# Two-layer AdaLN transformer: prologue work and feed-forward weight quantization moved into the first attention's block

## What was changed

The block that loads x and the identity, the call of `modulation` for layer 0 and both blocks of feed-forward weights are gone. Their work stands in attention 0's block. The loads of the start are issued at once, from two queues, each group with its own semaphore; x comes as the first sequence and the rest. The modulation's columns for attention 0 are made first; scale, gates and shift for the later parts are computed on 8 partitions (one per sequence) and spread to 128 partitions by four "G" jobs in steps -4 to -1, each of two matmuls with a selecting matrix. The split and swap of the attention weights on VectorE stands behind the first layer norm, and only the first K job waits for it. `FL` loads both layers' feed-forward weights at step 61 into an arena that the query weights and rotary tiles no longer need; `FQ` runs the ten quantizing operations of each layer, five per step, in steps 62 to 65; the two `FT` jobs of a layer transpose and copy, layer 0's in step 65 and layer 1's in step 66, the last. Two fills of constants move from VectorE to GpSimd. `ffn` gets the finished weights.

```diff
+        if s == -6:
+            slots[4].append(("WS",))
+        if -4 <= s < 0:
+            slots[7].append(("G", s + 4))
+        if s == PAIRS * B - 3:
+            slots[7].append(("FL",))
+        if PAIRS * B - 2 <= s < PAIRS * B + 2:
+            for n in range(5):
+                f, k = divmod((s - (PAIRS * B - 2)) * 5 + n, 10)
+                slots[n + 2].append(("FQ", f, k))
+        if s >= PAIRS * B + 1:
+            f = s - (PAIRS * B + 1)
+            slots[7].extend([("FT", f, 0), ("FT", f, 1)])
...
+        arena = sb("arena", [128, 9 * L])
+        rcs = arena[:, 0:4 * L].rearrange("p (r s l) -> p r s l", r=2, s=2)
+        wq_hi = arena[:, 4 * L:6 * L].bitcast(FP16).rearrange("p (s n) -> p s n", s=2)
+        wq_lo = arena[:, 6 * L:8 * L].bitcast(FP16).rearrange("p (s n) -> p s n", s=2)
+        hT = arena[:, 8 * L:9 * L]
+        f_w, f_r, f_m = [], arena[:, 2 * FW:3 * FW], arena[:, 3 * FW:4 * FW]
+        for f in range(2):
+            f_w.append(arena[:, f * FW:(f + 1) * FW])
...
-            for dst, src in ((wq, dram["wq"]), (wk, dram["wk"]), (wv, dram["wv"]),
-                             (wo[:], dram["wo"].rearrange("(j p) n -> p j n", p=128)),
-                             (cossin[:, 0, :], dram["cos"]), (cossin[:, 1, :], dram["sin"])):
-                sp.dma_start(dst, src).then_inc(loaded, 16)
+            x_in = dram["x"].rearrange("b (t p) d -> p (b t) d", p=128)
+            for dst, src in ((c_sb, dram["c"]), (wmod, dram["wmod"]), (ident[:], dram["ident"])):
+                sp.dma_start(dst, src).then_inc(ld_mod, 16)
+            sp.dma_start(x_sb[:, 0:QT, :], x_in[:, 0:QT, :]).then_inc(ld_x0, 16)
+            for dst, src in ((cossin[:, 0, :], dram["cos"]), (cossin[:, 1, :], dram["sin"])):
+                sp.dma_start(dst, src).then_inc(ld_rope, 16)
+            sp.dma_start(x_sb[:, QT:TILES, :], x_in[:, QT:TILES, :]).then_inc(ld_rest, 16)
+            sp.dma_start(wo[:], dram["wo"].rearrange("(j p) n -> p j n", p=128)).then_inc(ld_rest, 16)
...
+                elif kind == "FL":
+                    t.ropes(rope_sum, len(rope), 1)
+                    t.jobs(full, job[("A", B * PAIRS - 1)], 1)
+                    for f, names in enumerate(dram["ffn"]):
+                        for a, name in enumerate(names[0:2]):
+                            sp.dma_start(f_w[f][:, 3 * a * D:(3 * a + 2) * D].rearrange("p (t k) -> p t k", k=D),
+                                         name[0:256, :].rearrange("(t p) k -> p t k", p=128)).then_inc(ld_f, 16)
+                            sp.dma_start(f_w[f][0:96, (3 * a + 2) * D:(3 * a + 3) * D],
+                                         name[256:INNER, :]).then_inc(ld_f, 16)
+                        sp.dma_start(f_w[f][:, 6 * D:FW], names[2]).then_inc(ld_f, 16)
...
-            pe.wait_ge(loaded, 96)
+            pe.wait_ge(silu_ok, 1)
+            nc.tensor.transpose(ps_o[:, 0, 0:B], s_sb, ident[0:B, 0:B]).then_inc(tr_ok, 1)
+            pe.wait_ge(ct_ok, 1)
+            for j in range(2):
+                last = nc.tensor.matmul(ps_o[:, 1, j * B:(j + 1) * B], wmod[:, j * D:(j + 1) * D], cT,
+                                        start=True, stop=True)
+            last.then_inc(mt_ok, 1)
+            nc.tensor.matmul(ps_s[0:B, 0, :], cT, wmod[:, 2 * D:6 * D], start=True, stop=True).then_inc(m8_full, 1)
             pe.wait_ge(ready, 5)
-            pe.wait_ge(swapped, 1)
...
+                    if it == ("K", 0, 0):
+                        pe.wait_ge(swapped, 1)
...
+                elif kind == "G":
+                    pe.wait_ge(mod8_ok, 1)
+                    pe.wait_ge(chosen_ok, 1)
+                    for u in range(2):
+                        last = nc.tensor.matmul(ps_m[:, n % 2, u, :], chosen[:, 2 * it[1] + u, :],
+                                                mod8.rearrange("p k d -> p (k d)"), start=True, stop=True)
+                elif kind == "FT":
+                    f, part = it[1:]
+                    pe.wait_ge(f_quant, f + 1)
+                    for k, (k0, rows) in enumerate(K_TILES):
+                        if part == 0:
+                            for a in range(2):
+                                last = nc.tensor.transpose(ps_m[:, n % 2, a, k0:k0 + rows],
+                                                           f_w[f][0:rows, (3 * a + k) * D:(3 * a + k + 1) * D],
+                                                           ident[0:rows, 0:rows])
+                        else:
+                            last = nc.tensor.transpose(bank[0:rows, k * D:(k + 1) * D],
+                                                       f_w[f][:, 6 * D + k0:6 * D + k0 + rows], ident[:])
...
-            act.wait_ge(loaded, 96)
+            for dst, src in ((wk, dram["wk"]), (wv, dram["wv"]), (wq, dram["wq"])):
+                act.dma_start(dst, src).then_inc(ld_w, 16)
+            act.wait_ge(ld_mod, 48)
+            nc.scalar.activation(e_sb, c_sb, ACT.Exp, scale=-1.0).then_inc(exped, 1)
             nc.scalar.activation(ident16[:], ident[:], ACT.Copy).then_inc(ready, 1)
+            act.wait_ge(ld_w, 48)
...
+                elif kind == "G":
+                    nc.scalar.activation(mod_bc[:, 2 * it[1]:2 * it[1] + 2, :, :].rearrange("p b k d -> p b (k d)"),
+                                         ps_m[:, n % 2, :, :], ACT.Copy).then_inc(free[n % 2], 1)
+                elif kind == "FT":
+                    w_gu, w_dn = ffn_w[it[1]]
+                    if it[2] == 0:
+                        nc.scalar.activation(w_gu[:].rearrange("p (a n) -> p a n", a=2), ps_m[:, n % 2, :, 0:INNER],
+                                             ACT.Copy).then_inc(free[n % 2], 1)
+                    else:
+                        for k, (k0, rows) in enumerate(K_TILES):
+                            last = nc.scalar.activation(w_dn[0:rows, k, :], bank[0:rows, k * D:(k + 1) * D], ACT.Copy)
+                        last.then_inc(free[n % 2], 1)
...
-            nc.vector.memset(k_l1[DH0:DH0 + 1, :, :, :], SHIFT).then_inc(ready, 1)
-            nc.vector.memset(v_hi[:, :, :, :, DH0:DH0 + 1], 1.0).then_inc(ready, 1)
-            dve.wait_ge(loaded, 96)
-            dve.wait_ge(w_hi_done, 3)
...
-            last.then_inc(swapped, 1)
...
+            def link(ins):
+                n_link[0] += 1
+                ins.then_inc(chain, 1)
+                dve.wait_ge(chain, n_link[0])
+
+            dve.wait_ge(exped, 1)
+            link(nc.vector.tensor_scalar(e_sb, e_sb, 1.0, None, ALU.add))
+            link(nc.vector.reciprocal(e_sb, e_sb))
+            nc.vector.tensor_tensor(s_sb, c_sb, e_sb, ALU.mult).then_inc(silu_ok, 1)
+            dve.wait_ge(tr_ok, 1)
+            nc.vector.tensor_copy(cT, ps_o[:, 0, 0:B]).then_inc(ct_ok, 1)
+            dve.wait_ge(mt_ok, 1)
+            nc.vector.tensor_copy(modT[:, 0, :], ps_o[:, 1, 0:B])
+            nc.vector.tensor_scalar(modT[:, 1, :], ps_o[:, 1, B:2 * B], 1.0, None, ALU.add).then_inc(modT_ok, 1)
+            dve.wait_ge(ld_x0, 16)
+
+            def split_weights():
+                dve.wait_ge(w_hi_done, 3)
+                for whole, hi, lo in ((wk, wk_hi[:, 0, :], wk_lo[:, 0, :]), (wv, wv_hi[:], wv_lo[:]),
+                                      (wq, wq_hi[:, 0, :], wq_lo[:, 0, :])):
+                    nc.vector.scalar_tensor_tensor(out=lo, in0=whole, scalar=WSCALE, in1=hi, op0=ALU.mult,
+                                                   op1=ALU.subtract)
+                nc.vector.drain()
+                for w, heads in ((wk_hi, KV0), (wk_lo, KV0), (wq_hi, H0), (wq_lo, H0)):
+                    w4 = (w if heads == H0 else w[:]).rearrange("p s (h a c) -> p s h a c", h=heads, a=2)
+                    for a in range(2):
+                        last = nc.vector.tensor_copy(w4[:, 1, :, a, :], w4[:, 0, :, 1 - a, :])
+                last.then_inc(swapped, 1)
+                dve.wait_ge(m8_full, 1)
+                link(nc.vector.tensor_copy(mod8.rearrange("p k d -> p (k d)"), ps_s[0:B, 0, :]))
+                gates = mod8[:, 0:4:3, :]
+                nc.vector.tensor_scalar(mod8[:, 2, :], mod8[:, 2, :], 1.0, None, ALU.add)
+                nc.vector.tensor_scalar(sgn, gates, 0.0, 2.0, ALU.is_ge, ALU.mult)
+                link(nc.vector.tensor_scalar(mag.bitcast(I32), gates.bitcast(I32), 0x7FFFFFFF, None, ALU.bitwise_and))
+                link(nc.vector.tensor_scalar(mag, mag, 0.25, None, ALU.max))
+                nc.vector.scalar_tensor_tensor(out=gates, in0=sgn, scalar=-1.0, in1=mag, op0=ALU.add,
+                                               op1=ALU.mult).then_inc(mod8_ok, 1)
+
+            def quantize(f, k):
+
+                n = FW // BLK
+                amax, scale, rinv = (f_sc[:, u, :] for u in range(3))
+
+                def blocks(v):
+                    return v.rearrange("p (n k) -> p n k", k=BLK)
+
+                def spread(v):
+                    return v.unsqueeze(2).to_broadcast([128, n, BLK])
+                w = f_w[f]
+                nc.vector.drain()
```

(118 more changed lines are left out.)

## The program it belongs to

```python
mod = (silu(c) @ wmod).reshape(8, 6, 1, 128)          # sa, ca, ga, sb, cb, gb
ga = (2 * (ga >= 0) - 1) * max(|ga|, 0.25)            # gb likewise
h = layernorm(x) * (1 + ca) + sa
x = x + ga * attention(h)       # layer 0: 16 heads of 64, 4 KV heads, rotary; layer 1: 16 heads over the batch
h = layernorm(x) * (1 + cb) + sb
x = x + gb * ffn(h)
# ffn: fp4_linear(silu(fp4_linear(h, w_gate)) * fp4_linear(h, w_up), w_down), inner width 352
# fp4_linear quantizes both operands in blocks of 16:
scale = max(max|block| / 6, 1e-12); q = nearest_of_grid(block / scale) * scale
```

## Where the time went without the edit

| | us |
|---|---|
| median of 3 runs (lowest, highest) | 1547.29 (1547.27, 1548.33) |
| profiled execution: its own time / its span | 1553.07 / 1551.1 |
| first layer-norm statistics of attention 0 begin | 50.6 |
| attention 0: last residual add ends | 876.6 |
| weights 0: first instruction, feed-forward 0's statistics begin | 877.2, 896.2 |
| attention 1: last residual add ends | 1324.1 |
| weights 1: first instruction, feed-forward 1's statistics begin | 1324.7, 1343.7 |
| TensorE busy in 300 to 500 us, of 200 us | 188.4 |
| VectorE busy in 300 to 500 us, of 200 us | 158.0 |

### Profiler output for the unedited kernel

The page is one execution under the profiler, slowest core; times in us unless marked ns, Lnnn a source line. Parts: engine busy times, 40 slices in busy tenths (PEclk is TensorE's granted clock), DMA queues, the critical chain, the costliest instruction groups (busy, mean ns, idle before and its releaser), DMA issues. The chain is left out here.

```text
span 1551.1 us, 29838 instructions
## 1 busy us (share of the span) xinstructions
PE 1149.9 (74%) x10864; PEld 718.6 (46%) x10864; DVE 1105.2 (71%) x1557; ACT 608.0 (39%) x1176; POOL 841.0 (54%) x772
## 2 busy tenths in 40 slices
PE   2388999989999899999999436555448886165554
PEld 1135565645655556556565424333214676133343
DVE  2377978868789588797878458986227775469983
ACT  1134545545455354564546123332124330133331
POOL 0267878869788597987979213331026564023320
PEclk9578999999999899999999858988655898668896
DMA  2221212212121121221211000000000000000001
GB/s 69 74 43 43 43 33 53 43 31 49 34 55 37 24 63 33 53 43 22 63 33 33 15 0 1 0 0 1 14 11 1 1 1 1 14 0 0 1 0 55
DMA packets 48100, 42.17 MB, mean 27 GB/s; under 512 B 7734, under 2 KB 46154, under 8 KB 47946
## 3 DMA queue, kind: packets, MB, share of 16 engines
q1 hardware_dynamic: 47946, 40.14, 11.4%
HBM read 6.42 MB, written 2.10 MB: 5 GB/s over the span
## 5 line engine op out<-in xcount | busy, mean ns | idle before, releaser
L661 POOL TENSOR_TENSOR a_p_lo<-a_probs 128x512 f16<-128x512 f32 x384 | 418.6, 1113 | 29.1 <-ACT a_probs L515 25.3
L515 ACT ACTIVATE a_probs<-a_ps_s 128x512 f32<-128x512 f32 x512 | 304.0, 597 | 327.2 <-PE a_ps_s L447 322.7
L597 DVE TENSOR_REDUCE a_nmx<-a_ps_m 128x2 f32<-128x1024 f32 x256 | 311.0, 1216 | 33.4 <-PE a_ps_m L430 32.6
L463 PE MATMUL a_ps_o<-a_v_hi,a_probs 128*128 128x65 f16 x2048 | 243.0, 196 | 7.6 <-POOL a_p_lo L661 7.6
L464 PE MATMUL a_ps_o<-a_v_lo,a_probs 128*128 128x64 f16 x2048 | 240.3, 194 | 0.0
L465 PE MATMUL a_ps_o<-a_v_hi,a_p_lo 128*128 128x65 f16 x2048 | 240.0, 194 | 0.0
L463 PEld LDWEIGHTS a_ps_o<-a_v_hi,a_probs 128*128 128x128 bf16 x2048 | 189.3, 98 | 79.1 <-issue 48.5
L445 PE MATMUL a_ps_s<-a_qq,a_kk 128*128 128x512 f16 x512 | 198.0, 387 | 10.4 <-issue 6.2
L464 PEld LDWEIGHTS a_ps_o<-a_v_lo,a_probs 128*128 128x128 bf16 x2048 | 191.1, 99 | 25.1 <-issue 1.0
L447 PE MATMUL a_ps_s<-a_qq,a_k_l 65*128 65x512 f16 x512 | 198.6, 388 | 0.0
L465 PEld LDWEIGHTS a_ps_o<-a_v_hi,a_p_lo 128*128 128x128 f16 x2048 | 190.9, 98 | 0.0
(11 more groups left out here) (218 smaller groups left out, 2105.9 us busy)
## 6 DMA issues: line engine op xcount, KB each, us to landing
a_qq<-a_rhi SPq DMA_DIRECT2D x128, 128.0 KB, 2.4
a_qq<-a_rlo SPq DMA_DIRECT2D x128, 64.0 KB, 2.1
a_kk<-a_rhi SPq DMA_DIRECT2D x64, 64.0 KB, 2.0
a_k_l<-a_rlo SPq DMA_DIRECT2D x32, 64.0 KB, 2.0
out_x<-x_sb SPq DMA_DIRECT2D x1, 2048.0 KB, 8.7
a_qq<-a_nmT SPq DMA_DIRECT2D x64, 2.0 KB
m_w<-in_wmod SPq DMA_DIRECT2D x2, 384.0 KB
a_probs<-in_wq SPq DMA_DIRECT2D x1, 512.0 KB, 3.7
```

The costliest lines, as they stand in the source:

```text
L463: nc.tensor.matmul(out, hi, v_hi[:, b % 2, kt, g, 0:65], start=(kt == 0), stop=False)
L515: nc.scalar.activation(probs[:, p % 2, kt, h, :], ps_s[:, i % 2, :], ACT.Exp, scale=DH0 ** -0.5).then_inc(exp_done, 1)
L597: nc.vector.tensor_reduce(nmx[:, p % 2, i:2 * QT:QT], ps_m[:, n % 2, :, :], axis=X, op=ALU.max, negate=True).then_inc(free[n % 2], 1)
L661: nc.gpsimd.tensor_tensor(p_lo[:, p % 2, kt, h, :], pr, pr.bitcast(BF16)[:, 1:2 * L:2], ALU.subtract).then_inc(lo_pool, 1)
```

## Timing with the edit

New time over old: 0.961, so faster.

The changed kernel takes 1486.98 us (median of 4 runs, 1484.65 to 1489.43) against 1547.28 us before: ratio 0.961, 95% interval 0.9593 to 0.9626, 60.3 us less. The profiled execution took 1486.53 us with a span of 1484.7 us. TensorE is busy 78% of the span (74% before), with nearly the same work: 1153.0 us.

A forecast was written before the change was run, and what follows sets the result against it. TensorE, busy 188.4 of 200 us, bounds the untouched long middle; the change acts on three serial stretches where it mostly waits. 39 - 6 + 14 + 19 = 66 us, so 1547.3 - 66 = 1481 us, between 1473 and 1492.

The forecast's parts named there:

- Start: Kernel start: with c and wmod loaded first, exponential near 6 and first statistics near 11 instead of 50.63; 39 us saved.
- The split of the attention weights: Kernel start: the weight split fits behind the layer norm, while the hidden state is transposed.
- Gates in the fill: Pipeline fill: four gate jobs with 16 matmul rows run where TensorE is already busy 18.3 of 24 us; 6 us lost.
- Between attention 1 and feed-forward 1: Second copy of the serial stretch, 1324.7 to 1343.7 us: goes entirely, 19 us saved.
- Between attention 0 and feed-forward 0: Stretch of 19.0 us from memset to statistics: quantizing hidden, transposes and copies cost 5 us; net 14 us saved.
- should be hidden: Quantizing, about 10 us per layer, goes to VectorE steps without row maxima and under the output projection, so costs nothing.
- the transposes: Attention 0's tail: transposes, 1.4 + 0.8 us per layer, and their copies lie on its path around the projection: 5 us.
- The looped steps: Strongest way to end slower: 1.6 us more on each of 48 steps, 77 us, about 1558 us; slower had chance 0.02.

## Looking back

### Why the prediction was right, and where it was not

The measured 1487 us lies in the range of 1473 to 1492; the forecast was 1481, a gain of 66 where 60 was measured.

The main cause of the gain is that three stretches in which the engines worked one after another left the path. With the early loads and the modulation inside attention 0's block, the first statistics begin at 9.93 instead of 50.63 us; with the feed-forward weights made earlier, 20.2 us between attention 1's last add and the next statistics become 1.0 us, and 21.6 us behind attention 0's last residual product become 2.4. Each part was measured alone: the new start took 32.6 us off (1515.16 us), the moved weights 24.5 us (1523.26 us).

**Start, 39 us expected.** Right: 40.7 us. The exponential came at 6.29 us (expected near 6). The split of the attention weights was expected to fit behind the layer norm, and it did: without the gate jobs, the first exponential of the attention came 41.9 us after the statistics, against 41.5 us before.

**Gates in the fill, 6 us expected to be lost.** The gates were to cost this where the pipeline fills. Right, in size and cause: the stretch up to the first residual product grew by 5.3 us, to 169.5, and with the gate jobs left out it was 163.2 us. Kernels with the same start differ by 2 or 3 us here. The median of the sixteen fp32 passes took 1.05 us, where the quickest took 0.59: the granted clock was 0.50 from 30 to 50 us, the lower of the two levels (1.2 of 2.4 GHz), and the passes stood ahead of other work in TensorE's order.

**Between attention 1 and feed-forward 1, 19 us.** The weights of layer 1 leave this boundary entirely. Right: 19.2 us.

**Between attention 0 and feed-forward 0, net 14 us expected.** This is the step that failed. It held that quantizing "should be hidden", as it goes into steps in which VectorE has no row maxima left to make, and that the transposes cost 5 us on the tail. The stretch behind the last product gave the full 19.2 us, but the last interval between residual products (VectorE's multiplications of a sequence's output by its gate) grew by 10.6 us, from 65.8 to 76.4: net 8.6 us. The two costs were the other way round. Without the quantizing operations the interval is 68.8 us, so they cost 7.7 us, and the wait for the loads and the transposes together 3.0 us. Free time on VectorE was counted as a sum over the step; what mattered is that two of eight low halves of the probabilities (what cutting them to 16 bits leaves over) are made there, in order, and TensorE needs them. It stood 5.26 us for one of them, behind four quantizing operations, and 7.7 us in all; without the operations it stood 2.1 us.

Three things make up that loss, and the runs separate them roughly. The attention works on 64 pairs of heads, one after another, and pairs 60 to 63 are the last.

Between the outputs of pairs 60 and 61 it is order: VectorE stood 3.2 us for the loaded weights with a low half behind it, and when the same operations went to the end of the step, 11.28 us became the 7.06 us of before.

Between pairs 61 and 62 it is mostly contention: with reductions of one SBUF input in place of the quantizing operations, in the same order, 11.18 us became 7.22 (6.02 before). Two-input operations on VectorE took up to 2.00 us instead of 1.32, and over both stretches GpSimd's subtraction took 1505 ns on average instead of 1039 (1104 before). The Trainium skill, page "SBUF — State Buffer", section "Who interferes with whom", says that a VectorE instruction with two SBUF inputs contends with a GpSimd instruction that reads SBUF, and a reduction does not; the traces agree. Two inputs are not the whole of it here: an operation with one tensor input, a multiplication and maximum by constants, took 1.40 us instead of 0.74. Which operation cost how much of those 4 us stays open.

The third is TensorE's clock, which the prediction left out. After each of its two waits the granted clock was 0.50 for a while, the lower of the two levels, and in the whole interval 0.96, against 1.00 without the quantizing operations. The same 904 matmuls were busy 67.3 us instead of 64.4: 2.9 of the 7.7 us stand in the trace as slower matmuls, not as waiting. Not every wait had this effect: behind the one wait of 2.1 us that is left without the quantizing operations, the granted clock stayed at 1.00. No run tested the clock by itself.

**The sum.** The four terms as traced are 40.7 - 5.3 + 8.6 + 19.2 = 63.2 us, against the 66 forecast: the boundary behind attention 0 gave 5.4 us less than forecast, the other three 2.6 us more. The looped steps were not disturbed (592.0 us, 1.9 us shorter). With the table's other stretches the traces differ by 66.4 us, the medians by 60.3; 5.8 of those 6.1 us are what the profiled execution of before lay over its median. By medians, too, the miss is with the weights: they gave 24.5 us alone, where 14 + 19 = 33 were forecast, and the start gave 32.6, where 39 - 6 = 33 were. In the trace of the kernel with the weights alone, the two boundaries give 7.4 + 19.2 = 26.6 us. The other 2 us may lie in the last stretch, feed-forward 1, for which the forecast had no term: it took 209.5 us there, against 207.4 before, and 209.4 to 209.7 in all four kernels that quantize the weights early. In its middle, some 85 us, the granted clock was 0.84 in this kernel and in the changed one, 0.86 before. Why is open, and other stretches of these traces differ by more. That the total came within 6 us of the forecast thus owes something to luck: one term was 5.4 us too high and the other three 2.6 us too low in sum.

### What to carry to other kernels

Work that is moved off a serial stretch into an engine's idle time is hidden only if nothing that another engine waits for stands behind it in that engine's order: place it behind such items (moved to the end of the steps, the same operations cost 3.3 us less in the last interval here). Loads a step earlier than their first use should remove the wait for them; no run tried it. A wait of TensorE can cost more than itself, as the clock was at its lower level after both of its waits in the changed kernel. Before filling VectorE while GpSimd works, look at the inputs of the operations: here two-input operations took up to 2.00 us instead of 1.32 and GpSimd's subtractions 1505 ns instead of 1104, while with reductions of the same width they took 1039. And check the profiled execution against the median before its stretches are subtracted: here 5.8 us of a 66 us difference were that execution's own.

### What the runs showed of the hardware

The looped steps are a little shorter in the kernels with the gate jobs. From sequence 1's to sequence 7's residual product the kernels without gate jobs took 593.9, 594.1 and 594.5 us (before, moved weights alone, gates left out), the five with them between 588.3 and 592.0. This is more than scatter: the first part of it, to sequence 2's residual product, took 97.8 to 97.9 us in the three and 96.1 us in all five. So 2 to 6 us of what the gate jobs cost in the fill may come back later; the cause was not sought.
